# Layer 0's attention in rounds of four steps instead of two, and a later wait for the second halves of the keys in layer 1

## The chip, the cores and the metric

The kernel runs on all 8 cores of one Trainium2 chip. Each core computes one image of the batch of 8; the cores exchange nothing. The metric is the device time of the slowest core, in microseconds (us), taken as the median of several runs.

## The reference, cut to what matters

Two attention layers follow each other on an image of 512 channels and 1024 pixels (positions).

```python
# layer 0, per image: N = 1024 positions, 8 heads of 64
xf = (x * channel_gate).transpose()                    # N x 512
Q, K, V = heads(xf @ Wq.T + bq), heads(xf @ Wk.T + bk), heads(xf @ Wv.T + bv)
w = softmax(Q @ K.T / 8 + mask_bias)                   # 1024 x 1024 per head
y = layernorm(xf + (w @ V) @ Wo.T + bo)
# layer 1: q, k of 8 heads of 32 with a position term, v of 8 heads of 64
w1 = softmax(q.T @ k / sqrt(32), axis=queries)         # normalised over the queries' axis
out = conv1x1(mish(conv1x1(w1 applied to v, W1)), W2) + y
```

## The kernel before

All of layer 0's attention is done in **units**. A unit is one pair of heads and one half (512) of the queries, so there are 8 units (`UNIT`). A unit has 8 **steps**, one for each 128 keys, 64 steps in all. What TensorE (PE) does for a unit comes in three kinds:

- a **search** (`search`, L767; eight for a unit, ahead of it): two matmuls that give 128 queries' scores against all 1024 keys into `ps_s`; VectorE (DVE) reduces them to the queries' maxima (L1295). There is only one `ps_s`, so the next search waits for that reduction (`max_ok`).
- **scores** (`scores`, L785 and L786; one for a step): four matmuls into one of two buffers `ps_t`; ScalarE (ACT) takes the exponential of 128x1024 (L1023, `exps`). Step s may begin only when the exponential of step s-2 is done.
- **weigh** (`weigh`, L801; one for a step): values times exponentials, four matmuls with 64 columns of weights, summed into bank O. GpSimd (POOL) adds up the exponentials (L1629); DVE does the last add of a unit (L1314).

When a unit's searches are done, its maxima are turned (`("mx", i)`, L717, a small transpose), DVE splits them into two rows (`split_maxima`, L1302 and L1304; `nrow_ok`), and SP sends them into the queries' operand (`load_maxima`). The first search of unit i waits for the split of unit i-1's maxima: `if i: pe.wait_ge(nrow_ok, i)` stands in `search`. When a unit's steps are done, its sums are formed (`("z", i)`, L714), ACT inverts them (L1003, L1005), DVE refines that and scales the heads (L1222, L1224, `scale_heads` L1251), ACT and DVE split the result (`heads_high` L1043, `heads_low` L1264).

Twelve projections of 12 matmuls each (L624), eight of queries and keys and four of the output, are spread among the steps; they, the sums and the mean all use bank F, so each waits until the one before it there has been read out.

Before, the order was written as 32 **rounds** of two steps: two scores with up to three searches around them, perhaps a projection, and then the two weighs of the round before. So PE goes from full-width matmuls to 64-column ones and back 31 times; the last four weighs follow each other. `SEARCHES`, `PLACES`, `EARLY`, `LATE`, `CLOSING` say where the rest stands, `HIGHS` and `LOWS` when ACT and POOL split quarters of later weights. Each engine walks the same rounds in an order of its own.

Between the layers (`JOIN`) stand the last output projections, the normalisation and layer 1's projections. Their results go through DRAM and come back as `qs` and `ks`, each in four transfers for each pair of heads and half of the columns, `qs` first (`load_operands1`, L593). Layer 1's attention (`scores1`, `weigh1`) then runs over 4 pairs of heads with 8 steps each; a step's tile of keys is 128 columns of `ks`, but all of `qs`.

Of the kernel before, what the change touches and what calls it, by code (L numbers as in the profile page):

```python
# [16 lines left out]
ALU = mybir.AluOpType  # L17
# [42 lines left out]
for _name, _width in PACK_PARTS:  # L60
# [28 lines left out]
ROUNDS = STEPS // 2  # L89
EARLY = {19: ("wo", 0, 1)}  # L90
LATE = {0: ("q", 2, 0), 1: ("k", 3, 0), 2: ("k", 3, 1), 3: ("q", 3, 0), 4: ("q", 3, 1), 7: ("q", 2, 1), 8: ("q", 1, 1),
        11: ("q", 0, 1), 18: ("wo", 0, 0), 19: ("wo", 0, 2), 20: ("wo", 0, 3)}
CLOSING = {**{4 * i + 4: ("z", i) for i in range(UNITS - 1)}, **{4 * i + 2: ("mx", i + 1) for i in range(UNITS - 1)}}
MEAN_ROUND, VARIANCE_ROUND = 22, 26
SUM_ROUNDS = [c for c, w in CLOSING.items() if w[0] == 'z']


SEARCHES = {c: [] for c in range(ROUNDS)}
for _r, _c in enumerate((0, 0, 1, 1, 1, 2, 2, 2)):
    SEARCHES[_c].append((1, _r))  # L100
for _i in range(2, UNITS):
    for _r in range(2 * QT):
        SEARCHES[4 * _i - 5 + _r // 2].append((_i, _r))

PLACES = {c: ("between", "last") if c % 4 == 3 else ("ahead", "last") for c in range(ROUNDS) if SEARCHES[c]}
PLACES[1], PLACES[2] = ("between", "inside", "last"), ("ahead", "behind", "last")


def closing(c):

    return [w for w in (CLOSING.get(c), {MEAN_ROUND: ("lm", 0), VARIANCE_ROUND: ("lv", 0)}.get(c)) if w]

# [13 lines left out]
for _c in range(ROUNDS):  # L129
    for _w in (EARLY.get(_c), LATE.get(_c), *closing(_c)):  # L130
        if _w:
            WORK.append(_w)
            BANK[_w] = {"mx": "S0", "lv": "S1"}.get(_w[0], "F")
# [25 lines left out]
HIGHS = {14: (0, 1), 15: (2, 3), 18: (4, 5), 22: (6, 7), 26: (8, 9), 27: (10, 11)}  # L159
LOWS = {15: (0, 1), 16: (2, 3), 19: (4, 5), 23: (6, 7)}  # L160
# [31 lines left out]
def build(nc, ctx, x, pack, w_se2, w_qk, w_v, w_out, w_qk1, w_v1, w_1, w_2, pos_d, bv1_d, out):  # L192
# [133 lines left out]
    qk1_out, op1_in, v1_ok = [sem("qk1_out0"), sem("qk1_out1")], [sem("op1_in0"), sem("op1_in1")], sem("v1_ok")  # L326
    s1_ps, max1_ok, exp1_ok, zinv_ok, vs_ok, o1_half, o1_ps = (
# [36 lines left out]
    def normed(g, o):  # L364

        return yt[:, o, :] if g else bank["S0"]
# [36 lines left out]
    with nc.Block() as block:  # L403

        @block.sync
        def _(sp):
# [135 lines left out]
            for c in range(ROUNDS):  # L542
                i, r = c // 4, c % 4
                if LATE.get(c - 1) in QK0:
                    store_qk(LATE[c - 1])
                if r == 3 and i + 1 < UNITS:
                    load_maxima(i + 1)
                if c == 4:
                    load_keys(3)
                if (c == 1 or r == 0 and i) and i + 2 < UNITS:  # L550
                    load_queries(i + 2)
                if r == 0 and i and i + 1 < UNITS:
                    load_second_queries(i + 1)
                if c == 12:
# [3 lines left out]
                if c == 17:  # L558
# [3 lines left out]
                if c == 20:  # L562
                    load_keys(7)
                if c == 24:
# [3 lines left out]
                if c == 28:  # L568
# [3 lines left out]
                    sp.dma_start(bv1[:], bv1_d.partition_broadcast(P)).then_inc(pos_in, 16)  # L572

# [7 lines left out]
            def load_operands1(u, halves):  # L581
# [9 lines left out]
                for dst, first, parts in ((qs, 0, (0, 0, 1, 1)), (ks, QS1, (0, 1, 0, 1))):  # L591
                    for at_row, part in enumerate(parts):
                        sp.dma_start(dst[u % 2][at_row * DQ:(at_row + 1) * DQ, :, columns].bitcast(F32),  # L593
                                     qk1_d[u, part, first:first + QS1, columns].rearrange("(j d) n -> d j n", j=2)
                                     ).then_inc(op1_in[u % 2], 16)
# [24 lines left out]
        def _(pe):  # L620
# [15 lines left out]
            def project_out(g, o, chunks):  # L636
# [3 lines left out]
                for n in chunks:  # L640
                    c = order[n]
                    if o == 0 or n == CC - 1:
                        pe.wait_ge(al_ok, g * PAIRS + n + 1)
                    mm = product(dst, ((wo_part(0, o, c), ah[:, c, :]), (wo_part(0, o, c), al[:, c, :]),
                                       (wo_part(1, o, c), ah[:, c, :])), n == 0, n == CC - 1)
                if CC - 1 in chunks:
                    mm.then_inc(work_ps, 1)
# [1147 lines left out]
```

## Time and profile before

| | us |
|---|---|
| median of 3 runs | 473.78 (473.26 to 474.29) |
| the profiled execution, its own time | 474.06 |
| its span on the slowest core (core 4) | 472.3 |
| spans of the eight cores | 468.7 to 472.3 |
| PE busy in the span | 447.9 (95%) |
| DVE, ACT, POOL busy | 302.1, 235.2, 209.8 |
| granted PE clock of the cores | 0.999 to 1.000 |

The span is what the profile's instructions cover; the execution's own time has 1.8 us around it. Layer 0's attention lies at about 69 to 267 us of the span, the join at 267 to 321, layer 1's attention at 321 to 425.

### The profile page before, as it was taken

How to read it: one execution, taken by the hardware profiler on the slowest of the kernel's cores; microseconds unless marked ns; L12 is line 12 of the kernel's file. 1: busy time of each engine (PE TensorE's matmuls, PEld its weight loads, DVE VectorE, ACT ScalarE, POOL GpSimd, SP SyncE). 2: the span in 40 equal slices, each digit the busy share in tenths (PEclk: the TensorE clock that was granted, in tenths of full speed). 3: DMA queues.
4: the chain of work that ended last, by engine and by line, in shares of the span. 5: the costliest groups of instructions: out<-in, count | busy, mean ns of one | idle time of the engine just before them, and what ended most of it. 6: DMA issues, size and time to landing. Idle time of an engine off the chain costs nothing.

```text
span 472.3 us, 5653 instructions; the slowest of 8 cores (468.7 to 472.3 us)
## 1 busy us (share of the span) xinstructions
PE 447.9 (95%) x2016; PEld 275.0 (58%) x2016; DVE 302.1 (64%) x392; ACT 235.2 (50%) x349; POOL 209.8 (44%) x167
## 2 busy tenths in 40 slices
PE   2599999999999999999999999998999999999997
PEld 2478877665655546655544487886333333338885
DVE  2697656547565766566866767837887878853222
ACT  2664234335353656135677515314778787865500
POOL 9343406435456699648896220000444434257000
PEclk9999999999999999999999999999999999999999
DMA  7832207347221541180302002777752520000022
GB/s 197 275 70 34 51 15 168 124 117 179 66 91 47 156 93 66 34 172 1 122 7 61 1 0 112 172 180 227 202 129 51 117 62 2 0 1 0 0 90 89
DMA packets 18346, 42.28 MB, mean 90 GB/s; under 512 B 2872, under 2 KB 3256, under 8 KB 17542
## 3 DMA queue, kind: packets, MB, share of 16 engines
q1 hardware_dynamic: 18318, 41.92, 33.5%
q8 instruction: 16, 0.26, 0.2%
q14 instruction: 12, 0.10, 0.1%
HBM read 28.01 MB, written 11.67 MB: 84 GB/s over the span
## 4 chain that ended last, share of the span: by engine, by line
PE 81%; DVE 6%; DMA 5%; issue 3%; ACT 3%; SPq 1%; POOL 1%; ACTq 0%; DVEq 0%; POOLq 0%
PE ps_t L624 15%; PE ps_of L624 14%; PE ps_of L889 12%; PE ps_of L801 10%; PE ps_s L767 7%; PE ps_t L785 5%; PE ps_t L786 5%; PE ps_t L874 5%; PE ps_s L874 2%; DMA x_raw<-in_x 2%; PE ps_s L624 2%; DVE x_low L1351 1%; DMA ks<-queries_keys 1%; PE ps_of L714 1%; DVE max_minus L1295 1%
## 5 line engine op out<-in xcount | busy, mean ns | idle before, releaser
L1295 DVE TENSOR_REDUCE max_minus<-ps_s 128x1 f32<-128x1024 f32 x64 | 78.2, 1222 | 54.3 <-PE ps_s L767 54.3
L1629 POOL TENSOR_TENSOR prob_sum<-prob_sum,prob 128x1024 f32<-128x1024 f32 x37 | 88.2, 2384 | 34.7 <-ACT prob L1023 33.0
L1023 ACT ACTIVATE prob<-ps_t 128x1024 f32<-128x1024 f32 x64 | 63.1, 1025 | 54.8 <-PE ps_t L786 54.8
L1678 POOL TENSOR_TENSOR vs<-values,zinv 128x128 f32<-128x128 f32 x32 | 13.1, 411 | 110.0 <-DVE zinv L1532 110.0
L801 PE MATMUL ps_of<-prob,values 128*64 128x512 f32 x256 | 61.8, 604 | 0.0
L889 PE MATMUL ps_of<-prob,vs 128*64 128x512 f32 x256 | 61.5, 604 | 0.0
L624 PE MATMUL ps_of<-x_high,w_qk 128*128 128x512 f32 x160 | 54.5, 405 | 2.0 <-DVE w_qk L1193 1.8
L1527 DVE TENSOR_REDUCE max<-ps_t 128x1 f32<-128x1024 f32 x43 | 51.5, 1218 | 7.0 <-PE ps_t L874 7.0
L1141 ACT ACTIVATE prob<-ps_t,max 128x1024 f32<-128x1024 f32 x43 | 47.9, 1116 | 16.2 <-DVE max L1527 16.1
L785 PE MATMUL ps_t<-qa,ka 128*128 128x512 f32 x128 | 52.1, 407 | 1.5 <-ACT prob L1023 1.4
L786 PE MATMUL ps_t<-qb,kb 128*128 128x512 f32 x128 | 50.3, 393 | 0.0
L767 PE MATMUL ps_s<-ka,qa 128*128 128x512 f32 x128 | 42.5, 413 | 1.6 <-DVE max_minus L1295 1.6
L1629 POOL TENSOR_TENSOR prob_sum<-prob,prob 128x1024 f32<-128x1024 f32 x8 | 19.1, 2385 | 46.3 <-ACT prob L1023 46.3
L624 PEld LDWEIGHTS ps_of<-x_high,w_qk 128*128 128x128 f32 x160 | 31.0, 195 | 9.5 <-issue 2.3
L767 PEld LDWEIGHTS ps_s<-ka,qa 128*128 128x128 f32 x128 | 21.9, 188 | 23.2 <-DVE max_minus L1295 17.9
L889 PEld LDWEIGHTS ps_of<-prob,vs 128*64 128x64 f32 x256 | 15.7, 136 | 30.4 <-issue 20.7
L801 PEld LDWEIGHTS ps_of<-prob,values 128*64 128x64 f32 x256 | 15.6, 136 | 29.9 <-issue 26.1
L624 PE MATMUL ps_of<-x_low,w_qk 128*128 128x512 f32 x80 | 31.9, 399 | 0.0
L785 PEld LDWEIGHTS ps_t<-qa,ka 128*128 128x128 f32 x128 | 24.0, 188 | 11.5 <-ACT prob L1023 3.6
L874 PE MATMUL ps_t<-qs,ks 128*128 128x512 f32 x86 | 28.0, 423 | 2.4 <-DMA ks<-queries_keys 1.5
L1527 DVE TENSOR_REDUCE max<-ps_s 128x1 f32<-128x1024 f32 x21 | 25.6, 1217 | 2.8 <-PE ps_s L874 2.8
L786 PEld LDWEIGHTS ps_t<-qb,kb 128*128 128x128 f32 x128 | 24.1, 188 | 5.6 <-issue 0.5
(187 smaller groups left out, 737.2 us busy)
## 6 DMA issues: line engine op xcount, KB each, us to landing
queries_keys<-part_high SPq DMA_DIRECT2D x16, 256.0 KB, 2.4
queries_keys<-part_low SPq DMA_DIRECT2D x16, 256.0 KB, 2.9
x_raw<-in_x SPq DMA_DIRECT2D x4, 512.0 KB, 8.3
w_qk_raw<-in_w_qk SPq DMA_DIRECT2D x4, 512.0 KB, 14.7
w_v_raw<-in_w_v SPq DMA_DIRECT2D x2, 1024.0 KB, 11.7
qs<-queries_keys SPq DMA_DIRECT2D x16, 128.0 KB, 3.7
ks<-queries_keys SPq DMA_DIRECT2D x16, 128.0 KB, 5.1
w_raw<-in_w SPq DMA_DIRECT2D x2, 1024.0 KB, 6.6
```

The lines of the kernel that those rows point to most:

```text
L624: mm = pe.matmul(dst, w, m, start=first and n == 0, stop=last and n == len(pairs) - 1)
L767: mm = pe.matmul(ps_s[:, half(g)], qa[i % 3][:, j, q * P:(q + 1) * P], ka[slot][:, j, half(g)], start=True, stop=True)
L785: pe.matmul(dst, ka[slot][:, j, own], qa[i % 3][:, j, :], start=True, stop=False)
L786: mm = pe.matmul(dst, kb[slot][:, j, own], qb[i % 2][:, j, :], start=False, stop=True)
L801: mm = pe.matmul(ps_o[D * j:D * j + D, :], vt[:, t, u * P + D * j:u * P + D * j + D], prob[s % 4][:, j, :], start=t == 0, stop=t == NT - 1)
L874: mm = pe.matmul(ps_t1[k % 3][:, half(g)], ks[u % 2][:, j, t * P:(t + 1) * P], qs[u % 2][:, j, half(g)], start=True, stop=True)
L889: mm = pe.matmul(ps_of[D * j:D * j + D, half(g)], vs[s % 4][:, j, :], prob1[(2 * s + j) % 6][:] .rearrange("p j n -> p (j n)")[:, half(g)] ...
L1023: act.activation(prob[s % 4][:].rearrange("p j n -> p (j n)"), ps_t[s % 2][:].rearrange("p j n -> p (j n)"), ACT.Exp).then_inc(exp_ok, 1)
L1141: act.activation(prob1[k % 6][:].rearrange("p j n -> p (j n)"), ps_t1[k % 3], ACT.Exp, bias=nmax1[:, k:k + 1], accum_out=zsum1[:, k:k + 1] ...
L1295: dve.tensor_reduce(nmax[i % 2][:, r:r + 1], ps_s[:], AX_X, ALU.max, negate=True).then_inc(max_ok, 1)
L1527: dve.tensor_reduce(nmax1[:, k:k + 1], ps_t1[k % 3], AX_X, ALU.max, negate=True).then_inc(max1_ok, 1)
L1629: pool.tensor_tensor(zacc[i % 2][:], prob[(s - 1) % 4][:] if t == 1 else zacc[i % 2][:], prob[s % 4][:], ALU.add).then_inc(zacc_ok, 1)
```

## The change

Layer 0's rounds become 16 rounds of four steps. `FLOW` writes out each round's order for PE: `s` is a search, `S` a step's scores, `T` a transpose of maxima, `"in"` a search placed after the sixth of the next projection's twelve matmuls. After that PE does the four weighs of the same round, then what closes it (`CLOSING`): sums, maxima, mean or variance. Four of the transposes (the closing ones) now use bank T10; `search` is unchanged. The other engines follow the same list. The inverse deviation's square for the first half goes from ACT to DVE. The normalised values of the first half stay in `yt`, so that those four steps need not wait for each other. `residual` and two `normal_low` move behind the last step's add. Two more low quarters move behind it on POOL. In layer 1 the second halves of `ks` for the first two pairs get a semaphore of their own, on which PE waits at the fifth tile of keys.

```diff
-ROUNDS = STEPS // 2
-EARLY = {19: ("wo", 0, 1)}
-LATE = {0: ("q", 2, 0), 1: ("k", 3, 0), ...}
+ROUNDS = STEPS // 4
+PLAIN = ("s", "S", "S", "s", "S", "S", "s")
+FLOW = [
+    (("q", 2, 0), *PLAIN, "in", ("k", 3, 0), "s"),
+    ("s", "S", "S", "s", "in", ("k", 3, 1), "T", "S", "S", "s", "in", ("q", 3, 0), "s"),
+    (*PLAIN, "in", ("q", 3, 1), "s"),
+    PLAIN,
+    ("s", "S", "S", "s", "in", ("q", 2, 1), "S", "S", "s", ("q", 1, 1), "s"),
+    PLAIN,
+    (*PLAIN, "in", ("q", 0, 1), "s"),
+    PLAIN,
+    PLAIN,
+    ("s", "S", "S", "s", "S", "S", "T", "in", ("wo", 0, 0), "s"),
+    ("in", ("wo", 0, 1), "S", "S", "s", "in", ("wo", 0, 2), "S", "S", "s", "in", ("wo", 0, 3), "s"),
+    PLAIN,
+    PLAIN,
+    ("s", "S", "S", "s", "S", "S", "T"),
+    ("S", "S", "S", "S"),
+    ("S", "S", "S", "S"),
+]
+TURNS_INSIDE = {1: 1, 9: 5, 13: 7}
+CLOSING = {c: (("z", c // 2 - 1),) for c in range(2, ROUNDS, 2)}
+for _c, _i in ((2, 2), (4, 3), (6, 4), (10, 6)):
+    CLOSING[_c] += (("mx", _i),)
+CLOSING[11], CLOSING[13] = (("lm", 0),), (("lv", 0),)
...
-HIGHS = {14: (0, 1), 15: (2, 3), 18: (4, 5), 22: (6, 7), 26: (8, 9), 27: (10, 11)}
-LOWS = {15: (0, 1), 16: (2, 3), 19: (4, 5), 23: (6, 7)}
+HIGHS = {7: (0, 1, 2, 3), 9: (4, 5, 6, 7), 12: (8, 9), 13: (10, 11)}
+LOWS = {8: (0, 1), 9: (2, 3), 12: (4, 5)}
...
@@ PE
+                for item in FLOW[c]:
+                    if item == "S":
+                        scores(next(steps))
+                    elif item == "s":
+                        search(*next(searches))
+                    elif item == "T":
+                        do(("mx", TURNS_INSIDE[c]))
...
-                if c:
-                    weigh(2 * c - 2)
-                    weigh(2 * c - 1)
+                for s in range(4 * c, 4 * c + 4):
+                    weigh(s)
                 for work in closing(c):
                     do(work)
...
-                    pe.wait_ge(op1_in[u % 2], 256 + 128 * (u // 2))
+                    pe.wait_ge(op1_in[u % 2], 192 + 128 * (u // 2))
+                if t == NT // 2 and j == 0 and u < 2:
+                    pe.wait_ge(late_keys_in[u], 64)
...
@@ DVE
+                for work in closing(c - 1):
+                    if work[0] == "mx":
+                        split_maxima(work[1])
+                def follow(n):
...
+                    if n == (1 if c in (8, 10, 12) else 0) and not second and i:
+                        add(8 * i - 1)
+                    if n == 0 and second and i:
+                        evict(("z", i - 1))
+                        scale_heads(i - 1)
+                    if n == 1 and second and i:
+                        heads_low(i - 1)
...
+                    if item in ("s", "in"):
+                        search(*next(searches))
+                        follow(done)
+                        done += 1
```

## Rows read from the trace of the kernel before

**Rows 1.** The page's chain that ended last, share of the span by engine.

```profile
PE 81%; DVE 6%; DMA 5%; issue 3%; ACT 3%; SPq 1%; POOL 1%; ACTq 0%; DVEq 0%; POOLq 0%
```

**Rows 2.** Timeline of PE, one change to weighs and back: start, us, what.

```profile
136.39 0.61 PE L767 MATMUL ps_s<-ka,qa 128*128 128x512 f32 x2
136.94 1.94 PE L801 MATMUL ps_of<-prob,values 128*64 128x512 f32 x8
138.81 0.74 PE L767 MATMUL ps_s<-ka,qa 128*128 128x512 f32 x2
139.39 0.40 PE L785 MATMUL ps_t<-qa,ka 128*128 128x512 f32 x1
```

**Rows 3.** Timeline of PE, the four weighs in a row and what follows.

```profile
263.81 3.65 PE L801 MATMUL ps_of<-prob,values 128*64 128x512 f32 x16
267.39 0.50 PE L624 MATMUL ps_t<-attn_high,w_out 128*128 128x512 f32 x1
```

**Rows 4.** Timeline of PE and DVE, a transpose of maxima and the next search.

```profile
117.77 0.27 PE L717 MATMUL ps_s<-consts,max_minus 128*8 128x128 f32 x1
118.40 0.28 DVE L1304 TENSOR_TENSOR max_row<-ps_s,max_row 8x128 fp32r<-8x128 f32 x1
118.93 0.70 PE L767 MATMUL ps_s<-ka,qa 128*128 128x512 f32 x2
```

**Rows 5.** Timeline of PE and DVE, a search inside a projection and the next.

```profile
79.44 0.62 PE L767 MATMUL ps_s<-ka,qa 128*128 128x512 f32 x2
80.09 1.23 DVE L1295 TENSOR_REDUCE max_minus<-ps_s 128x1 f32<-128x1024 f32 x1 [1.54 <-PE ps_s L767]
81.03 0.39 PE L624 MATMUL ps_of<-x_high,w_qk 128*128 128x512 f32 x1
81.38 0.73 PE L767 MATMUL ps_s<-ka,qa 128*128 128x512 f32 x2
```

**Rows 6.** Timeline of PE and DVE after a unit's sums: searches and the sums' readout.

```profile
108.09 0.72 PE L767 MATMUL ps_s<-ka,qa 128*128 128x512 f32 x2
108.85 1.22 DVE L1295 TENSOR_REDUCE max_minus<-ps_s 128x1 f32<-128x1024 f32 x1 [1.23 <-PE ps_s L767]
110.00 0.69 DVE L1222 TENSOR_TENSOR ps_of<-ps_of,z_inverse 128x512 f32<-128x512 f32 x1
111.33 1.22 DVE L1295 TENSOR_REDUCE max_minus<-ps_s 128x1 f32<-128x1024 f32 x1
112.46 0.69 DVE L1251 TENSOR_TENSOR ps_of<-heads,ps_of 128x512 f32<-128x512 f32 x1
```

**Rows 7.** Timeline of ACT and PE: an exponential and the scores waiting for it.

```profile
257.13 1.00 ACT L1023 ACTIVATE prob<-ps_t 128x1024 f32<-128x1024 f32 x1
258.19 0.50 PE L785 MATMUL ps_t<-qa,ka 128*128 128x512 f32 x1 [0.85 <-ACT prob L1023]
```

**Rows 8.** Timeline of PE, first and last of nine large waits in layer 0's attention.

```profile
76.55 0.74 PE L767 MATMUL ps_s<-ka,qa 128*128 128x512 f32 x2 [0.41 <-DVE max_minus L1295]
261.76 0.50 PE L785 MATMUL ps_t<-qa,ka 128*128 128x512 f32 x1 [0.51 <-ACT prob L1023]
```

**Rows 9.** DMA issues: what, count, KB each, median us from issue to landing.

```profile
w_raw<-in_w SPq DMA_DIRECT2D x2, 1024.0 KB, 6.6
w_out_raw<-in_w_out SPq DMA_DIRECT2D x1, 1024.0 KB, 9.2
qs<-queries_keys SPq DMA_DIRECT2D x16, 128.0 KB, 3.7
ks<-queries_keys SPq DMA_DIRECT2D x16, 128.0 KB, 5.1
```

**Rows 10.** Timeline of DVE, the unit's last add alone and beside POOL.

```profile
101.58 1.22 DVE L1314 TENSOR_TENSOR prob_sum<-prob_sum,prob 128x1024 f32<-128x1024 f32 x1
174.62 2.29 DVE L1314 TENSOR_TENSOR prob_sum<-prob_sum,prob 128x1024 f32<-128x1024 f32 x1
```

**Rows 11.** Timeline of SP's queue and PE where layer 1's attention begins.

```profile
313.05 1.73 SPq L593 DMA_DIRECT2D qs<-queries_keys  x4
314.82 1.85 SPq L593 DMA_DIRECT2D ks<-queries_keys  x4
321.46 1.20 PE L874 MATMUL ps_t<-qs,ks 128*128 128x512 f32 x4 [1.46 <-DMA ks<-queries_keys]
```

More of the change, by code:

```diff
@@ L112, in closing @@
+TURNS_INSIDE = {1: 1, 9: 5, 13: 7}
[3 more added lines that the diff above has]
+CLOSING[11], CLOSING[13] = (("lm", 0),), (("lv", 0),)
+SEARCHES = [(i, r) for i in range(1, UNITS) for r in range(2 * QT)]
+SEARCHED = [sum(flow.count("s") + flow.count("in") for flow in FLOW[:c]) for c in range(ROUNDS + 1)]
+assert SEARCHED[-1] == len(SEARCHES)
 def closing(c):
-    return [w for w in (CLOSING.get(c), {MEAN_ROUND: ("lm", 0), VARIANCE_ROUND: ("lv", 0)}.get(c)) if w]
+    return CLOSING.get(c, ())
@@ L117, with works @@
+def works(c):
+    return [("mx", TURNS_INSIDE[c]) if item == "T" else item for item in FLOW[c] if item == "T" or isinstance(item, tuple)]
 JOIN = [("z", 7), ("wo", 1, 0), ("wo", 1, 1), ("wo", 1, 2), ("wo", 1, 3), ("qk1", 0, 0), ("qk1", 1, 0), ("lm", 1),
@@ L129 @@
 for _c in range(ROUNDS):
[L130 to L133, printed above, removed]
+    for _w in (*works(_c), *closing(_c)):
+        WORK.append(_w)
+        BANK[_w] = {"mx": "T10" if _w in closing(_c) else "S0", "lv": "S1"}.get(_w[0], "F")
 _n = 0
@@ L1413, in _ @@
-                if hunted:
-                    search(*hunted[-1])
-                if c in LATE and not bank_is_due:
-                    evict(LATE[c])
-                if r == 1 and i:
-                    scale_heads(i - 1)
-                if c == MEAN_ROUND + 1:
-                    for o in range(2, CC):
-                        center(0, o)
-                if c == 27:
-                    normal(0, 0)
-                if c == 28:
-                    normal_low(0, 1)
-                    normal(0, 2)
@@ L1427, in _ @@
-                if c == 29:
-                    normal(0, 3)
-                if c == 30:
-                    for o in range(CC):
-                        residual(1, o)
-                if c == 29:
-                    normal_low(0, 3)
-                for s in (2 * c, 2 * c + 1):
-                    if i == UNITS - 1 and s in DVE_ADDS[:-1]:
-                        add(s)
+                i, second = c // 2, c % 2
+                for work in closing(c - 1):
+                    if work[0] == "mx":
+                        split_maxima(work[1])
@@ new lines, in _ @@
+                searches, done, owed = iter(SEARCHES[SEARCHED[c]:SEARCHED[c + 1]]), 0, None
+                for item in FLOW[c]:
+                    if item in ("s", "in"):
+                        search(*next(searches))
+                        follow(done)
+                        done += 1
+                    if owed and item in ("s", "S"):
+                        evict(owed)
+                        owed = None
+                    if item == "T":
+                        split_maxima(TURNS_INSIDE[c])
+                    if item in QK0:
+                        owed = item
+                    elif isinstance(item, tuple):
+                        evict(item)
@@ L1439, in total @@
+                if c == 14:
+                    add(8 * i - 1)
+                    evict(("lv", 0))
+                    for o in range(CC):
+                        normal(0, o)
+                if c == 15:
+                    normal_low(0, 0)
+                    add(60)
+                    normal_low(0, 1)
+                    add(61)
+                    evict(("z", i - 1))
+                    scale_heads(i - 1)
+                    add(62)
+                    heads_low(i - 1)
             def total(o):
```

203 lines of the change are left out of this document (99 added, 104 removed).

## The prediction, made before the changed kernel was run

> **What bounds the kernel.** I read the page's chain first: PE carries 81% of it, no other engine over 6% [rows 1]. So the question is what PE issues and where it waits, and I read PE's timeline through layer 0's attention, from the start of each instruction to the start of the next, because the durations overlap. Then I put the timelines of DVE and ACT beside it wherever the new order would make PE wait for them. Last I read the DMA table and SP's queue at the start of layer 1.
>
> **Fewer changes of width.** Two matmuls of a search take 0.46 when full-width work follows (two of the 0.23 by which such matmuls follow each other) and 0.55 when a weigh follows: 0.09 for the change [rows 2]. Eight weigh matmuls take 1.87 until the search starts, sixteen take 3.58 [rows 2, 3]; the difference gives 0.214 each, so 0.15 of either is the change back. The search behind it takes 0.58 instead of 0.46: 0.12 more [rows 2]. One visit to the weighs thus costs 0.36 beyond its work. Visits fall from 31 to 16: 15 x 0.36 = **5.4 us less**.
>
> **Waits of before that go.** Nine larger waits of PE stand in this stage, the first at 76.55 and the last at 261.76 [rows 8]; start less the end of the work before, each plus some 0.1 for the slower first search or scores behind it, they come to 6.2 us. Some are searches only 1.4 behind another, some wait for an output projection's bank, three near the end for ACT's exponentials (one of them shows 0.85 idle [rows 7]). Four smaller ones of 0.2 follow transposes: the search at 118.93 starts 1.16 after the transpose although scores stand between [rows 4]. Together 7.0. The new order has none of these places, so I take all of it off and count the new order's own waits afresh: **7.0 us less**.
>
> **New wait 1: the first search behind a closing transpose.** In rounds 3, 5, 7 and 11 the first item is the first search of a unit. It waits for the split of the maxima whose transpose closes the round before. Before, scores stood between the two. DVE's second operation ends 118.68, which is 0.91 after the transpose's start [rows 4]; with 0.06 from an end to a released start (as 258.13 to 258.19 [rows 7]) PE stands 0.97 with nothing to do. Queued behind this search are all of the round's scores, and behind them ACT, so nothing hides it. 4 x 0.97 = **3.9 us more**.
>
> **New wait 2: the third search (or the transpose) of odd rounds.** In rounds 3, 5, 7, 9, 11, 13 DVE does after the first search the sums' two operations and `scale_heads`, and only then the second search's reduction. From the first search's start PE is ready for the third item at 0.57 + 1.85 + 0.46 + 1.85 = 4.73 (1.85: two scores, eight matmuls of 0.231). On DVE the first reduction starts at 0.76, the sums' operations at 1.91, and are through at 3.24 [rows 6]; `scale_heads` holds 0.61 of its 0.69, so the second reduction starts at 3.85, ends 5.07 and frees PE at 5.13. Before, the reduction stood ahead of `scale_heads` (111.33 against 112.46 [rows 6]). The wait is 0.40, and 0.1 for the restart, six times: **2.9 us more**.
>
> **New wait 3: searches inside projections.** From one search to the next DVE needs 0.65 + 1.23 + 0.06 = 1.94; two search matmuls and six of a projection fill only 1.82 (79.44 to 81.26), so the search starts at 81.38 instead of 81.26, and it holds PE 0.11 longer than usual [rows 5]. Before, that happened once. `FLOW` has 14 such neighbours, and one transpose in the place of a search: 14 x 0.23 + 0.12 = **3.3 us more**.
>
> **Smaller ones.** Three transposes now stand among full-width matmuls: no row shows it there. Before, a transpose took 0.03 out of a change of width that was paid anyway; its own 0.27 [rows 4] is the upper bound. I take 0.25 each, 0.7. `("wo", 0, 0)` needs bank F, which `heads_low(3)` frees some 0.45 late, since it stands behind the delayed second reduction. Rounds 14 and 15 have four scores in a row: the third needs the first one's exponential, 0.2 to its start, 1.0, and 0.06 [rows 7], against 0.93 of scores that fill it: 0.35 and 0.1, twice: 0.9. In sum **2.1 us more**.
>
> **What I cost at nothing.** The projection in round 0 now covers the maxima's transfer. ACT's and POOL's moved quarters, totals and squares lie in gaps of those engines; by adding up POOL's 2.4 an add, its last add of unit 6 ends some 0.5 before ACT needs it, so that cover is thin. DVE gets the square in round 14 and passes it on into the adds before the last sums; there PE stood 0.3 before, and I find it 0.4 now. `residual` and `normal_low` behind the last add wait inside 27 projection matmuls (6.1 us). SP issues the same transfers; the keys of unit 3 leave about as long before their search as before.
>
> **Layer 1.** PE stands 1.46 before the first tile, for `ks` [rows 11]. These four were issued from 314.82 to 316.67; at 5.1 to landing [rows 9] the last of them ends the wait. The four of `qs` are through SP's queue at 314.78; with 3.7 they have landed by about 318.5, before PE is free at 320.0. What is behind is all on PE, so the gain stays: bounds 0 and 1.5, I take **1.4 us less**.
>
> **Sum.** -5.4 - 7.0 + 3.9 + 2.9 + 3.3 + 2.1 = -0.2 for layer 0; with layer 1 **-1.6 us**. On the profiled execution that is a span of 472.3 - 1.6 = 470.7 and, with the 1.8 around it, 472.5; the runs' median 473.78 lies 0.28 under that execution's 474.06, so I predict **472.2**.
>
> **A rule weighed.** DVE's add of 128x1024 takes 1.22 alone and 2.29 while POOL works [rows 10]. The Trainium skill, "SBUF — State Buffer", Who interferes with whom, says that a VectorE instruction with two SBUF inputs and a GpSimd instruction that reads SBUF lock each other out for a whole instruction. The trace agrees: 1.07 more is less than one whole add of POOL, which had then already begun. By the row alone, with each add waiting for the other engine's, the sum stays -1.6; by the rule, wherever two such operations do meet, it would be what the rival of locked-out adds gives.
>
> **Rivals.**
>
> *Late weights on ACT (slower).* `w_out` is now issued at the start of round 7 (behind the maxima's two transfers), and ACT takes all four of its quarters at the end of the same round, ahead of `keep_heads` and round 8's exponentials. At 6.6 to landing [rows 9] ACT is done about when round 8's first scores are. At the 9.2 that this very transfer took [rows 9] it is 2.5 late, and PE waits at the third scores, with 0.1 for the restart: 472.2 + 2.6 = 474.8. From about 8.2 on nothing of the gain is left; 9.2 is about where it measures as slower. For it: the 9.2 itself. Against: that one was queued behind a unit's queries, the new one is not. 0.20, with what a failing of the two thin covers (POOL's adds, round 3's keys) would add.
>
> *Locked-out adds.* POOL and DVE both have two-input SBUF work in rounds 14 and 15. If two of DVE's five operations there take the 1.1 more of [rows 10], the last sums come up to 1.1 later, to which PE's wait in the join adds directly: 473.3, no measurable change. For it: both engines' adds are now bunched. Against: each add waits for the other engine's. 0.12. The rule of the Trainium skill above is the page's side of this.
>
> *Layer 1's wait stays.* If `qs` lands with `ks`, 473.6, the same. For it: they share the queue and overlap. 0.12.
>
> *Search waits hidden.* If the search's neighbours inside projections don't stand, because the reduction starts earlier behind a projection, new wait 3 goes and we get 472.2 - 3.3 = 468.9. Against: [rows 5] shows it. 0.10.
>
> *The change as a whole does what it is said to and the new waits 1 and 2 don't appear:* 472.2 - 6.8 = 465.4. It needs DVE to take the split or the sums faster than its rows, for which nothing speaks: 0.02.
>
> **Chances.** The forecast has 0.44; its own range is 471.2 to 473.2, nearly all of it faster. A measurement of this kernel can tell 0.2% (0.95 us) from no change; faster means under 472.8, slower over 474.7. Faster: 0.41 of the forecast, 0.12 of the last two rivals and 0.04 where the two rivals at 473.3 and 473.6 come only in part, 0.57. Same: 0.03 of the forecast, 0.20 of those two and 0.02 of late weights that are a little late, 0.25. Slower: 0.18 of late weights. The range takes in the search rival's near end and the late weights with a margin: 469.2 to 475.2.
>
> **What would show it.** Right: 16 groups of L801 with 16 matmuls each; four gaps of about 1 us on PE between L717 and L767; six waits of 0.4 for L1295 in odd rounds; a search every 1.94 inside projections; scores(0) without a wait; layer 0's attention (69.2 to the last weigh's end) as long as before, 198 us; the first L874 right behind L624. Wrong: a gap at ACT's quarters in round 8, waits for POOL's adds at L1023, or an attention stage more than 2 us shorter or longer.

## The result and the profile after

The changed kernel takes 476.73 us (median; 476.43 to 476.77), the kernel before, run beside it, 473.77. The ratio is 1.006 with a 95% interval of 1.004 to 1.008: it is slower by about 3.0 us. Some executions fall into a slower state, in which the cores of one die show a lower granted clock (here one of 536.53); the ranges and ratios below leave them out, while the medians count them, which moves none of them by more than 0.3 us. The prediction was 472.2, within 469.2 to 475.2, and faster. It missed the sign, and the time lies outside its range. The profiled execution took 476.69 us, with a span of 474.9.

The chain of the work that ended last, share of the span by engine, kernel after:

```profile
PE 74%; DVE 16%; issue 4%; DMA 2%; ACT 2%; SPq 0%; ACTq 0%; DVEq 0%
```

PE still carries it, but DVE's share has gone from 6% to 16% [rows 1]. In three stretches the time of the profiled executions moved like this (with 0.1 ahead of them it makes the 2.6 between the spans of 472.3 and 474.9):

| stretch | before, us | after, us | difference | predicted |
| --- | --- | --- | --- | --- |
| layer 0's attention: start of round 0 (a search before, a projection's first matmul after) to the end of the last weighing (69.22 to 267.39; 69.36 to 271.26) | 198.17 | 201.90 | +3.7 | -0.2 |
| from there to layer 1's first score (321.46; 324.30) | 54.07 | 53.04 | -1.0 | -1.4 |
| the rest of the span | 150.8 | 150.6 | -0.2 | 0 |

So layer 1 went nearly as forecast and layer 0's attention did not. Layer 1's wait of 1.46 [rows 11] is gone; the first scores stand straight behind the projection. PE's timeline, after (start, duration, what):

```profile
324.07 0.39 PE L646 MATMUL ps_of<-w_v,x_low 128*128 128x512 f32 x1
324.30 1.07 PE L903 MATMUL ps_t<-qs,ks 128*128 128x512 f32 x4
```

In the attention the weighings are joined as planned (compare [rows 2, 3]), and the first of the forecast waits is there in rounds 3, 5, 7 and 11. PE's and DVE's timelines, after; in brackets the idle time and what ended it:

```profile
110.95 3.65 PE L830 MATMUL ps_of<-prob,values 128*64 128x512 f32 x16
...
115.40 0.27 PE L741 MATMUL ps_t<-consts,max_minus 128*8 128x128 f32 x1
116.02 0.28 DVE L1346 TENSOR_TENSOR max_row<-ps_t,max_row 8x128 fp32r<-8x128 f32 x1
116.56 0.71 PE L791 MATMUL ps_s<-ka,qa 128*128 128x512 f32 x2 [0.89 <-DVE max_row L1346]
...
118.44 0.69 DVE L1264 TENSOR_TENSOR ps_of<-ps_of,z_inverse 128x512 f32<-128x512 f32 x1
119.17 0.70 DVE L1266 SCALAR_TENSOR_TENSOR ps_of<-ps_of,z_inverse 128x512 f32<-128x512 f32 x1
119.90 0.70 DVE L1296 TENSOR_TENSOR ps_of<-heads,ps_of 128x512 f32<-128x512 f32 x1
120.50 1.22 DVE L1337 TENSOR_REDUCE max_minus<-ps_s 128x1 f32<-128x1024 f32 x1
121.78 0.73 PE L791 MATMUL ps_s<-ka,qa 128*128 128x512 f32 x2 [0.36 <-DVE max_minus L1337]
```

The search at 116.56 starts 1.16 after the transpose, as the one at 118.93 did before [rows 4]; the difference is that scores stood between them then. The search at 121.78 is new wait 2: DVE does three operations between two reductions where before it did two [rows 6].

What the prediction had not put there is in rounds 8, 10 and 12. DVE's timeline, the last addition of units 3, 4 and 5, after:

```profile
181.59 3.05 DVE L1356 TENSOR_TENSOR prob_sum<-prob_sum,prob 128x1024 f32<-128x1024 f32 x1
208.23 3.05 DVE L1356 TENSOR_TENSOR prob_sum<-prob_sum,prob 128x1024 f32<-128x1024 f32 x1
238.16 3.02 DVE L1356 TENSOR_TENSOR prob_sum<-prob_sum,prob 128x1024 f32<-128x1024 f32 x1
```

Around the first of these, the timelines of POOL (additions), of ACT (the exponential that waits) and of PE (the weighing that waits for that one), after:

```profile
181.18 2.39 POOL L1674 TENSOR_TENSOR prob_sum<-prob,prob 128x1024 f32<-128x1024 f32 x1 [0.61 <-ACT prob L1053]
183.64 5.67 POOL L1674 TENSOR_TENSOR prob_sum<-prob_sum,prob 128x1024 f32<-128x1024 f32 x2
184.76 1.02 ACT L1053 ACTIVATE prob<-ps_t 128x1024 f32<-128x1024 f32 x1 [2.32 <-DVE prob_sum L1356]
185.84 1.08 PE L830 MATMUL ps_of<-prob,values 128*64 128x512 f32 x4 [0.35 <-ACT prob L1053]
```

The same addition takes 1.22 alone [rows 10]. Here POOL's addition for the next unit began 0.41 ahead of it and ended at 183.57; DVE's ended 1.07 after that, at 184.64, which is nearly a whole addition by itself. So DVE's addition made next to no headway until POOL was through. Then it was POOL that lost: its next two took 5.67 together where two take 4.8. In round 10 the long addition delays the next reductions and with them the bank of an output projection:

```profile
212.47 0.73 PE L791 MATMUL ps_s<-ka,qa 128*128 128x512 f32 x2 [0.18 <-DVE max_minus L1337]
213.95 0.47 PE L646 MATMUL ps_of<-attn_high,w_out 128*128 128x512 f32 x1 [0.75 <-DVE y L1275]
```

### The profile page after: what moved, and what is told of

Same layout as the page of the kernel before. It is cut to its first block, busy times and chain, and to the rows that moved or that the text cites. A ratio compares the mean times of both kernels' runs of the same rounds, so it can differ in the third digit from the quotient of the medians.

```text
span 474.9 us, 5656 instructions; the slowest of 8 cores (473.0 to 474.9 us)
## 1 busy us (share of the span) xinstructions
PE 447.3 (94%) x2016; PEld 274.9 (58%) x2016; DVE 310.7 (65%) x393; ACT 233.5 (49%) x348; POOL 213.2 (45%) x167
## 4 chain that ended last, share of the span: by engine, by line
PE 74%; DVE 16%; issue 4%; DMA 2%; ACT 2%; SPq 0%; ACTq 0%; DVEq 0%
PE ps_of L646 17%; PE ps_t L646 13%; PE ps_of L918 12%; PE ps_of L830 9%; PE ps_s L791 6%; PE ps_t L903 5%; DVE max_minus L1337 4%; PE ps_t L814 3%; PE ps_t L815 3%; DMA x_raw<-in_x 2%; PE ps_s L903 2%; PE ps_s L646 2%; DVE prob_sum L1356 2%; DVE x_low L1393 1%; PE ps_of L738 1%
## 5 line engine op out<-in xcount | busy, mean ns | idle before, releaser
L1674 POOL TENSOR_TENSOR prob_sum<-prob_sum,prob 128x1024 f32<-128x1024 f32 x37 | 89.3, 2413 | 39.1 <-ACT prob L1053 37.1
L830 PE MATMUL ps_of<-prob,values 128*64 128x512 f32 x256 | 58.9, 599 | 0.7 <-ACT prob L1053 0.7
L830 PEld LDWEIGHTS ps_of<-prob,values 128*64 128x64 f32 x256 | 16.8, 136 | 34.3 <-issue 29.4
```

Of the source, the lines that this page charges most:

```text
L830: mm = pe.matmul(ps_o[D * j:D * j + D, :], vt[:, t, u * P + D * j:u * P + D * j + D], prob[s % 4][:, j, :], start=t == 0, stop=t == NT - 1)
L1674: pool.tensor_tensor(zacc[i % 2][:], prob[(s - 1) % 4][:] if t == 1 else zacc[i % 2][:], prob[s % 4][:], ALU.add).then_inc(zacc_ok, 1)
```

## The experiments

Theory A: layer 0's 3.7 us are waits for DVE, each a loss of its own: the two that the prediction had (the first search of a unit behind the read-out of the maxima, the third behind the scaling of the heads) and the long additions that it had not. The rivals: the long additions are hidden beside other work; DVE's order is one chain, so that a wait taken away comes back at the next search; and the prediction's own late weights on ACT. Each diff is against the changed kernel unless said. The ratios are to the kernel before, run on the same chip (its medians lie between 473.64 and 474.06); differences to the changed kernel are to its 476.73. "Round 8 took 8.88" means the time from the first weighing of round 7 to the first of round 8.

**The late additions.** Three kernels move only them. The first puts them behind the first reduction:

```
-                    if n == (1 if c in (8, 10, 12) else 0) and not second and i:
+                    if n == 0 and not second and i:
                         add(8 * i - 1)
```

> The changed kernel with one edit: in rounds 8, 10 and 12 VectorE makes its last addition of a unit behind the first row maximum, as in rounds 2, 4 and 6, and not behind the second. Theory A (the additions of 3.05 us, locked out by GpSimd's addition of the next unit, and what waited for them, are the loss that the prediction missed): the 3.05 us additions are gone in rounds 10 and 12, in round 8 one of at most 2.5 us is left because GpSimd then works on quarters of the weights, TensorE's stops before the last weighing of rounds 8 and 12 go, and the kernel takes 2.5 to 3.2 us less than the changed one, about 473.7. Rival B (the loss is spread over the new waits of the rounds; the long additions lie beside other work): within 0.5 us of the changed kernel, 476.2 to 477.2. Rival C (the place was chosen since the earlier one delays the second row maximum by an addition): the searches of these rounds wait instead, and the time is 476 to 478.

The second gives steps 31, 39 and 47 to POOL:

```
-DVE_ADDS = [s for s in range(STEPS) if s % NT in (... (7,))]
+DVE_ADDS = [s for s in range(STEPS) if s % NT in (... (7,)) and s not in (31, 39, 47)]
...
-                    if n == (1 if c in (8, 10, 12) else 0) and not second and i:
+                    if n == 0 and not second and i and c not in (8, 10, 12):
```

> The changed kernel with the last additions of units 3, 4 and 5 (steps 31, 39 and 47) made by GpSimd, none by VectorE in rounds 8, 10 and 12. Theory A: no addition of VectorE is longer than 1.3 us, the waits of ScalarE for it go, and VectorE is relieved of 3 x 3.05 us; 2.5 to 3.5 us less than the changed kernel, 473.2 to 474.2. Against it stands that GpSimd's addition takes 2.4 us where VectorE's takes 1.2, and that its quarters of the weights stand behind it: if a wait for GpSimd takes the place, the gain is half of that or less, 475 to 476. Rival B: 476.2 to 477.2.

The third puts all of them behind the second reduction:

```
-                    if n == (1 if c in (8, 10, 12) else 0) and not second and i:
+                    if n == 1 and not second and i:
```

> The changed kernel with the last addition behind the second row maximum in rounds 2, 4 and 6 too. Theory A: these additions now meet GpSimd's first addition of the next unit and last about 3 us in place of 1.22, and each costs TensorE 0.6 to 1.4 us, as they do in rounds 8, 10 and 12: 478.5 to 480.5. Rival B (what the addition meets does not matter to the end): 476.4 to 477.2.

Measured: 476.15 behind the first reduction (ratio to before 1.005, 1.0035 to 1.0064), 474.68 on POOL (1.0018, 1.0007 to 1.003), 481.00 with all behind the second (1.015, 1.0132 to 1.0168). The second lies between what theory A and its own reservation gave, the third 0.5 over the range. With POOL, rounds 9, 10 and 13 got 0.6, 1.2 and 0.9 shorter, 2.7 in sum, and the last one 0.7 longer, because POOL's additions are now late there. With all additions behind the second reduction rounds 2, 4 and 6 got 1.7, 0.7 and 1.8 longer, 4.2 in sum, which is the whole of the 4.3 measured. There the lock-out and the search that waits for it look like this (DVE's and PE's timelines of the kernel with all of them late):

```profile
105.52 2.98 DVE L1356 TENSOR_TENSOR prob_sum<-prob_sum,prob 128x1024 f32<-128x1024 f32 x1
108.43 1.21 DVE L1337 TENSOR_REDUCE max_minus<-ps_s 128x1 f32<-128x1024 f32 x1
109.69 0.73 PE L791 MATMUL ps_s<-ka,qa 128*128 128x512 f32 x2 [1.68 <-DVE max_minus L1337]
```

So the cause is shown by taking it away and by adding it: an addition locked out for about 3 us cost 0.6 to 1.2 where it was taken away and 0.7 to 1.8 where it was added. But moving them ahead gained 0.6 and not the 2.5 to 3.2 of theory A; here its rival C was right. DVE's timeline of that kernel and PE's:

```profile
179.15 2.34 DVE L1356 TENSOR_TENSOR prob_sum<-prob_sum,prob 128x1024 f32<-128x1024 f32 x1
181.41 1.21 DVE L1337 TENSOR_REDUCE max_minus<-ps_s 128x1 f32<-128x1024 f32 x1
182.68 0.73 PE L791 MATMUL ps_s<-ka,qa 128*128 128x512 f32 x2 [0.54 <-DVE max_minus L1337]
```

In round 8 the earlier addition meets POOL's quarters of the weights (2.34), and even one of 1.22, in round 12, stands ahead of the second reduction and makes the third search wait 0.64. Rounds 9, 10 and 13 got 2.4 shorter in sum, rounds 8 and 12 0.8 and 0.9 longer, and that is where the gain went. An addition that costs nothing by itself delays the reduction behind it.

**Layer 1's wait alone.** Two kernels part the change in two. The first is the kernel before with this part only (the second halves of the keys are counted by a semaphore of their own), the second the changed kernel without it. The core of the first:

```
-                    pe.wait_ge(op1_in[u % 2], 256 + 128 * (u // 2))
+                    pe.wait_ge(op1_in[u % 2], 192 + 128 * (u // 2))
+                if t == NT // 2 and j == 0 and u < 2:
+                    pe.wait_ge(late_keys_in[u], 64)
```

> The kernel before with only the change of layer 1: its first scores wait for the first halves of the keys' rows and all the rest, and the second halves are waited for at the fifth tile. Theory A (layer 1's stop of 1.46 us goes and comes back nowhere): 1.3 to 1.5 us less than before, 472.3 to 472.5. Rival D (the late halves stop the fifth tile, or the first searches' read-out only moves the stop): within 0.4 us of before.

> The changed kernel with layer 1 waiting for all rows of its first keys again, so only the rounds of four steps are left of the change. Theory A (the two parts of the change add up): 1.1 to 1.5 us more than the changed kernel, 477.8 to 478.2, that is 4.0 to 4.4 over the kernel before. Rival B (the rounds of four alone cost no more than the whole change; layer 1's wait is hidden here): 476.4 to 477.0.

Measured: 472.38 (ratio 0.9972, 0.9961 to 0.9983), 1.3 under the kernel before, and 477.69 (1.0086, 1.0068 to 1.0103), 1.0 over the changed kernel. Layer 1's part gains as predicted, and the rounds of four alone cost 3.7 us. Layer 1's first score in the second kernel, PE:

```profile
325.68 1.19 PE L901 MATMUL ps_t<-qs,ks 128*128 128x512 f32 x4 [1.17 <-DMA ks<-queries_keys]
```

The wait is 0.3 shorter than before [rows 11], and so is the gain, a little under the 1.1 expected at least.

**The wait for the maxima's read-out.** The closing transposes of rounds 2, 4, 6 and 10 write bank T10, not the searches' bank, so the first search of the next unit has no need of their read-out:

```
                     if i:
-                        pe.wait_ge(nrow_ok, i)
+                        pe.wait_ge(nrow_ok, i - 1 if BANK["mx", i - 1] == "T10" else i)
```

> The changed kernel with one edit: the first search of rounds 3, 5, 7 and 11 does not wait until VectorE has read the transposed maxima out, since these maxima lie in a bank of their own and not in the search's. Theory A (new wait 1 of the prediction, 0.97 us in each of four rounds): the four waits of 0.89 us are gone; the third search, which waits for VectorE, waits some 0.2 us longer than its 0.36; 2.8 to 3.8 us less than the changed kernel, 472.9 to 473.9. Rival B (VectorE sets the pace of these rounds, so what the first search gives the third takes back): less than 1 us, 475.7 to 476.7.

Measured: 472.60 (ratio 0.9971, 0.9958 to 0.9984), 4.1 us less than the changed kernel, a little more than expected. PE's timeline of this kernel:

```profile
114.98 0.27 PE L741 MATMUL ps_t<-consts,max_minus 128*8 128x128 f32 x1
115.01 0.71 PE L791 MATMUL ps_s<-ka,qa 128*128 128x512 f32 x2
117.39 0.62 PE L791 MATMUL ps_s<-ka,qa 128*128 128x512 f32 x2
120.26 0.73 PE L791 MATMUL ps_s<-ka,qa 128*128 128x512 f32 x2 [0.39 <-DVE max_minus L1337]
```

The search starts 0.03 after the transpose instead of 1.16. The third search's wait is 0.39 against 0.36: nothing was passed on within the round, because DVE's first reduction moved ahead as well. It now starts straight behind the split, at 115.81, and no longer behind split and search (117.30). Each of the four rounds is 1.1 shorter, 4.4 in sum.

In round 8 the shift also parted the two additions. DVE's and POOL's timelines of this kernel:

```profile
177.87 1.22 DVE L1356 TENSOR_TENSOR prob_sum<-prob_sum,prob 128x1024 f32<-128x1024 f32 x1
178.04 3.28 POOL L1674 TENSOR_TENSOR prob_sum<-prob,prob 128x1024 f32<-128x1024 f32 x1 [1.23 <-ACT prob L1053]
```

Here DVE's began first, kept its 1.22, and POOL's took 0.9 longer. Round 9 got 0.6 shorter, as much as with the addition on POOL. So a short addition in the late place cost round 9 nothing: the loss there was the lock-out and not the addition. Round 8 itself got 0.6 longer, since its third scores now wait 0.35 for ACT, and took that back.

**The scaling of the heads.** In rounds 3, 5, 7 and 11 it goes behind the second reduction:

```
+                    late = c in (3, 5, 7, 11)
                     if n == 0 and second and i:
                         evict(("z", i - 1))
+                    if n == late and second and i:
                         scale_heads(i - 1)
-                    if n == 1 and second and i:
+                    if n == 1 + late and second and i:
                         heads_low(i - 1)
...
-                        if s % 4 == 1 and second and 0 < i < UNITS - 1:
+                        if s % 4 == (2 if c in (3, 5, 7, 11) else 1) and second and 0 < i < UNITS - 1:
                             heads_high(i - 1)
```

> The changed kernel with one edit: in rounds 3, 5, 7 and 11 VectorE scales the unit's heads behind its second row maximum and not ahead of it, and takes their low parts behind its third; ScalarE takes the high parts one exponential later. Theory A (new wait 2 of the prediction): the waits of 0.34 to 0.37 us of the third search (0.55 with the restart) go in four rounds and come back nowhere: 1.8 to 2.3 us less than the changed kernel, 474.4 to 474.9. Rival B (the scaling moves behind the second maximum and delays the third or ScalarE's exponential by as much): within 0.5 us of the changed kernel.

Measured: 474.30 (ratio 1.0006, 0.9992 to 1.0019), 2.4 us less than the changed kernel, 0.6 for each of the four rounds: theory A, slightly over its 1.8 to 2.3, and not given back. The third search, in PE's timeline of this kernel, without a wait:

```profile
119.09 0.61 PE L791 MATMUL ps_s<-ka,qa 128*128 128x512 f32 x2
121.43 0.62 PE L791 MATMUL ps_s<-ka,qa 128*128 128x512 f32 x2
```

**All four.** The two last edits, the three additions on POOL, and in the join the residual of the first block behind the scaling of the last unit's heads:

```
-            residual(1, 0)
             evict(("z", 7))
             scale_heads(UNITS - 1)
-            residual(1, 1)
+            residual(1, 0)
             heads_low(UNITS - 1)
+            residual(1, 1)
```

> Four edits in one on the changed kernel: GpSimd makes the additions 31, 39 and 47 (measured alone: 2.0 us), no wait for the read-out of the transposed maxima, the scaling behind the second row maximum, and in the join the residual of the first block behind the scaling of the last unit. Theory A (each wait is a loss of its own, and they add up): no wait of TensorE over 0.5 us between rounds 3 and 12, 7 to 9 us less than the changed kernel, 467.7 to 469.7, some 5 us under the kernel before. Rival B (VectorE's order makes one chain, and a wait taken away moves to the next search): 3 us less at most, 473.5 to 474.5.

Measured: 469.50 (ratio 0.992, 0.9898 to 0.9942), 7.2 us less than the changed kernel. The separate gains of 4.1, 2.4 and 2.1 come to 8.6; with the join's 0.45 on PE (the wait at 281.52 for the low parts of unit 7) to 9.0. Rounds 3, 5, 7 and 11 gave all they should (1.74 each, 7.0 in sum), and 1.8 of the sum is missing, most of it where POOL and ACT were not ready: round 8 took 10.23 instead of 8.88. There the scores wait 1.08, so the time is within theory A's range, but its "no wait over 0.5" is not true.

**What held round 8.** My theory was POOL, whose sums run late, with its quarters of the weights in between:

```
-LOWS = {8: (0, 1), 9: (2, 3), 12: (4, 5)}
+LOWS = {8: (0,), 9: (1, 2), 10: (3,), 11: (4, 5)}
```

> The kernel of the four edits (469.5) with GpSimd's low quarters of the weights at other places: one ahead of the additions of round 8, two of round 9, one of round 10, and the two of layer 1's weights in round 11 and not 12. Theory A (with TensorE's waits gone GpSimd is late: the scores at 176.31 wait 1.08 us, and those at 258.69 1.03, for an exponential that waits for GpSimd's sums): both waits go, 2.0 to 2.5 us less, 467.0 to 467.5. Rival B (the quarters only move GpSimd's lateness to another round): 469 to 470.

Measured: 468.03 (ratio 0.9873, 0.9853 to 0.9892), 1.5 less than with the four edits, not 2.0 to 2.5. The wait at the end went (rounds 13 to 15 took 1.2 less), that of round 8 stayed (the round took 10.44). ACT's and PE's timelines of this kernel:

```profile
172.53 2.19 ACT L1001 ACTIVATE w_out<-w_out_raw 128x512 fp32r<-128x512 f32 x4 [2.85 <-DMA w_out_raw<-in_w_out]
176.17 0.50 PE L814 MATMUL ps_t<-qa,ka 128*128 128x512 f32 x1 [1.35 <-ACT prob L1053]
```

For round 8 the theory fell. ACT waits 2.85 us for the output weights to land, the exponentials stand behind that, and the scores behind them. It is the mechanism of the prediction's late weights, in a kernel whose rounds have become shorter than the transfer.

Two more kernels on this base. One gives the additions 31 and 47 back to DVE, behind the second reduction (the quarters as in the four edits):

> The kernel of the four edits, but the additions 31 and 47 made by VectorE again behind the second row maximum; only 39 stays with GpSimd. Theory A (from the time between weighings: rounds 8 and 9 took 23.90 us with VectorE's addition and the search freed, 24.68 with GpSimd's; rounds 12 to 15 38.25 and 38.60): 1.1 us less than the kernel of the four edits, 468.4. Rival B (the addition that is locked out for 3.05 us costs the same in every setting, 0.6 to 1 us each): 470.5 to 471.5.

Measured: 468.62 (0.9894, 0.987 to 0.9918), 0.9 less than the four edits. In round 8 the addition no longer meets POOL's and takes 1.22, because the exponentials that POOL waits for are late; in round 12 it still stops PE (0.62 with the restart). The total came within 0.2 of theory A's 468.4, but only half by its working: rounds 12 to 15 took 38.22, as it had it, while rounds 8 and 9 took 24.85 and not 23.90, because scores still wait 1.25 in round 8. The rounds account for 0.3 of the 0.9; the rest is luck as far as the traces tell. What a late addition costs depends on what it meets. The other adds to the moved quarters the later scaling in round 13, with the low parts behind its transpose:

> The kernel of the four edits with the quarters moved, and in round 13 too the scaling of the heads behind the second row maximum. Theory A: the transpose of round 13 no longer waits 0.36 us (0.55 with the restart): 0.5 us less than with the quarters alone, 466.5 to 467.0. Rival B: the low parts, taken later, delay what follows, and the time is that of the quarters alone or more.

Measured: 467.54 (0.9862, 0.9842 to 0.9882), 0.5 less than the quarters alone, as theory A had it; the time is over its range because the quarters alone had given less than expected. The last two kernels test the late weights. ACT takes the four quarters at the end of round 8 and not of round 7, POOL its own in rounds 9 and 10. First on the changed kernel:

```
-HIGHS = {7: (0, 1, 2, 3), 9: (4, 5, 6, 7), 12: (8, 9), 13: (10, 11)}
-LOWS = {8: (0, 1), 9: (2, 3), 12: (4, 5)}
+HIGHS = {8: (0, 1, 2, 3), 9: (4, 5, 6, 7), 12: (8, 9), 13: (10, 11)}
+LOWS = {9: (0, 1, 2), 10: (3,), 12: (4, 5)}
```

> The changed kernel with one change of order: ScalarE takes the high parts of the four quarters of the output weights at the end of round 8 and not of round 7, and GpSimd their low parts in rounds 9 and 10. Theory A (in the changed kernel ScalarE waits 1.35 us for these weights to land, but nothing that TensorE needs is late for it): within 0.4 us of the changed kernel, 476.3 to 477.1. Rival L (the prediction's late weights: the landing delays round 8's exponentials and is a part of the 3 us): 1 to 2 us less, 474.7 to 475.7.

and then on the fastest one:

> The fastest kernel so far (467.54) with the same move of the quarters of the output weights to the end of round 8. There ScalarE waits 2.8 us for their landing, the heads are kept and the exponentials of round 8 made behind it, and TensorE's scores at 176.05 wait 1.14 us (1.33 with the restart). Theory A (the rounds are now shorter than the weights' way from DRAM, so the landing is the release of round 8): that wait goes, 1.0 to 1.4 us less, 466.1 to 466.5. Rival B (the quarters delay round 9's exponentials or GpSimd's sums there by as much): 467.2 to 468.

Measured: 476.69 (1.0062, 1.005 to 1.0075), no difference to the changed kernel, and 466.59 (0.9851, 0.9837 to 0.9864), 0.95 less than without the move and a little under the 1.0 expected at least (the two kernels' runs just fail to overlap, 466.89 the lowest before and 466.83 the highest now; in the traces round 8 is 1.4 shorter). So the late weights have no part in the loss of the changed kernel, and are the release of round 8 once the loss is mended. The wait in round 8 is gone there, and the round takes 8.86 again. The edit also takes the last low quarter out of POOL's round 8; that this was not the release is argued from the kernel before it, where taking one of two away made the round no shorter. The chain of this fastest kernel, 7.2 us under the kernel before (473.77) and 10.1 under the changed one:

```profile
PE 83%; DVE 8%; ACT 3%; issue 3%; DMA 2%; SPq 0%; DVEq 0%; ACTq 0%
```

**What a visit to the weighings costs.** The last search of rounds 0 to 12 goes between the second and the third weighing:

```
                 for s in range(4 * c, 4 * c + 4):
+                    if held and s % 4 == 2:
+                        search(*next(searches))
                     weigh(s)
```

(`held` is true where a round's `FLOW` ends with a search, which is then left out ahead of the weighings.)

> The changed kernel with one visit more to the 64-wide weights in each of rounds 0 to 12: the last search of a round stands between the second and the third weighing, not ahead of the first. The engines' work and orders are otherwise the same. Theory A (a visit costs TensorE what the prediction took, 0.36 us, and it is the start's share that counts): 13 x 0.36 = 4.7 us more than the changed kernel, 481.4. Theory A2 (the visit costs what the starts in the changed kernel's trace show on its two sides together, 0.26 us): 3.4 us more, 480.1. Rival B (the change of width is hidden in the loading of weights): within 0.7 us of the changed kernel. Less than either is possible where a later search ends one of the waits of 0.2 to 0.4 us.

Measured: 478.09 (1.0083, 1.0064 to 1.0103), 1.4 more than the changed kernel, under both theories and over the rival's 0.7. PE's timeline of this kernel:

```profile
97.59 1.94 PE L830 MATMUL ps_of<-prob,values 128*64 128x512 f32 x8
99.45 0.73 PE L791 MATMUL ps_s<-ka,qa 128*128 128x512 f32 x2
100.12 1.94 PE L830 MATMUL ps_of<-prob,values 128*64 128x512 f32 x8
101.98 0.73 PE L791 MATMUL ps_s<-ka,qa 128*128 128x512 f32 x2
```

Sixteen weigh matmuls and the search take 101.98 - 97.59 = 4.39; the changed kernel's sixteen take 3.59 there (97.97 to 101.56) and a search among full-width work 0.46. The visit costs 0.34, against 0.36 predicted; rounds 4 and 8, where little else moved, grew by 0.32 and 0.34. Thirteen of them are 4.4 us, and the trace shows where the rest of it went. The third search of rounds 3, 5, 7 and 11 no longer comes too early, so its wait is gone (4 x 0.6), and the last weighings of rounds 8 and 12, which come later, no longer wait for the exponential (0.59 and 0.62). Six searches behind half a projection no longer come too early either: rounds 1, 2 and 6 grew by only 0.11 to 0.12, which gives 0.23 each, 1.4. Against this, PE now waits ahead of the sums of rounds 2, 4, 6 and 8 (0.2 to 0.3 each) and 12 (0.8), 1.9 in all: 4.4 - 3.6 - 1.4 + 1.9 = 1.3, where 1.4 was measured. This experiment is no clean measurement of the end, then, but a clean one of the price.

## Why the prediction was wrong

The step that failed is "What I cost at nothing", with the rival of the locked-out adds that it leaned on. No term and no rival has DVE's last addition in rounds 8, 10 and 12, where the diff puts `add(8 * i - 1)` behind the second search, in the very time in which POOL makes the next unit's first addition. The rival placed the lock-out in rounds 14 and 15 alone, where the additions took 1.22, and argued that "each add waits for the other engine's"; that holds inside a unit, but a unit's last addition and the next unit's first have nothing between them. Measured: 2.1 us back when they are gone from DVE, 2.7 before POOL's lateness at the end. Each took 1.8 more than alone, where the rival had priced a meeting at 1.1.

**A rule weighed**: the row alone (2.29 against 1.22, [rows 10]) was taken for the nearer price. The runs decide for the rule of the Trainium skill, "SBUF — State Buffer", Who interferes with whom: where DVE's addition began 0.41 behind POOL's of 2.39 it took 3.05, until POOL's end and one addition more. The prediction misread its row: POOL was not at an addition then, but at quarters of the weights, which take 1.25 each. POOL's timeline before:

```profile
169.73 2.51 POOL L1653 TENSOR_TENSOR w_out<-w_out_raw,w_out 128x512 fp32r<-128x512 f32 x2
174.55 3.51 POOL L1653 TENSOR_TENSOR w_out<-w_out_raw,w_out 128x512 fp32r<-128x512 f32 x2
```

DVE's addition began at 174.62, 0.07 behind the first of the second pair, and ended at 176.91, 1.1 behind that quarter's end. The same kernel had a third size, on DVE and POOL:

```profile
229.18 1.74 DVE L1314 TENSOR_TENSOR prob_sum<-prob_sum,prob 128x1024 f32<-128x1024 f32 x1
228.53 1.30 POOL L1646 TENSOR_TENSOR channel_sum<-square,square 128x512 f32<-128x512 f32 x1
```

That one ended 1.09 behind POOL. So the 2.29 was the same lock-out behind a shorter instruction, and no nearer price for an addition that meets an addition.

The other steps:

- **Fewer changes of width**: held. 16 groups instead of 31; a visit costs 0.34, so 5.1 us and not 5.4.
- **Old waits gone**: those places are gone, but for a wait for an output projection's bank (0.75 at 213.95, 0.73 at 192.02 before), which goes with the late addition. What they were worth was not measured by itself.
- **New wait 1** (3.9): right in place, nearly in size. Four waits of 0.89, where each of the rounds lost 1.1 (0.97 forecast); taking them away gave 4.1.
- **New wait 2** (2.9): right in place, too small (its own 0.50 six times is 3.0). Searches waited 0.34 to 0.37, started 0.5 late and then held PE 0.1 longer; removing the wait made each of four rounds 0.6 shorter, and round 13 too. Six times that is 3.6.
- **New wait 3** (3.3): searches at 78.59 and 80.64 stand 2.05 apart, the 1.94 and the 0.11 of the restart, as [rows 5] had it. No run changed it by itself, but in the visits' kernel one such neighbour came to 0.23, as forecast.
- **Smaller ones** (2.1): four scores in a row: the third started 0.36 late and held PE 0.1 longer, twice, as forecast; the output projection 0.40 once (0.45 forecast).
- **Join**, costed at nothing: 0.45 at 281.52, since `heads_low(7)` now stands behind the low parts and a residual, slowed by POOL's quarters.
- **Layer 1** (-1.4): -1.3 alone and -1.0 within the change.
- **Late weights on ACT**, the rival to which the chance of slower was given: ACT waited 1.35 for them (6.7 from issue to landing, nearer to 6.6 than to 9.2), and it cost nothing. Slower came true by another mechanism.

Put together, between the -1.6 predicted and the +3.0 measured lie 4.6 us: 2.7 for the additions, 0.7 for wait 2, 0.45 for the join, 0.3 that the visits saved less, 0.2 to 0.5 more for wait 1 and 0.1 to 0.4 that layer 1 saved less. That is 4.5 to 5.0. The old waits are in this sum only as they were predicted; errors that cancel each other would not show.

## What to carry to other kernels

Where a change moves a two-input operation of VectorE, read from the new order which operation of GpSimd it will meet, in every round, and price a meeting, where GpSimd's began first, at the rest of its instruction plus VectorE's own time. A longer round saves changes on the tensor engine but concentrates the other engines' work: ask of each moved operation what stands behind it on its engine, and of each wait whether what it protects is in the same bank as what follows. The gain lay next to the loss: with a wait that nothing needed taken away, a scaling and a residual moved by one place, three additions given to GpSimd and the quarters of the weights placed anew, the same rounds of four became 7.2 us faster than the kernel before instead of 3.0 slower (1.0 to 1.3 of it from layer 1's part).

## What the runs showed of the hardware

- An addition on VectorE of 128x1024 with two inputs in SBUF takes 1.22 us alone and 3.02 to 3.05 where it starts 0.4 behind one of GpSimd (2.39). Behind shorter instructions of GpSimd it took 1.74 and 2.29, and it always ended 1.07 to 1.1 after GpSimd's. Where it started 0.17 ahead, it kept 1.22 and GpSimd's took 3.28. The reductions of VectorE beside them, which read PSUM, kept their 1.21 to 1.23. GpSimd's two additions after such a meeting took 5.67 instead of 4.8.
- A single visit from 128-wide to 64-wide weights and back costs the tensor engine 0.34 us beyond its work, and moving work into it changes when later waits fall due: 4.4 us of visits gave 1.4 at the end.
- A search that has waited also costs more than its wait: with 0.36 idle shown, it started 0.5 late and held the engine 0.66 instead of 0.55, 0.6 in all.
